# Block-diagonal input products and a new deal of the mixture over the steps of a recurrence

## The diff under test

It does five things. (1) Input products: the reverse direction's parts are also stored with the 8 steps of each block reversed (copies by ScalarE in `prepare`, two more stores per tile). The x tile then holds forward rows on partitions 0 to 63 and reverse rows on 64 to 127, and one product with a block-diagonal 128x128 weight makes a gate's part for both directions and all 16 images. (2) The biases of a block are one product instead of two. (3) The mixture's parts are dealt anew over 64 steps instead of 53; the base sum moves from GpSimd to VectorE, the second gelu of a pair moves to the next step, `h2` and `cs` get a second buffer, and the spread products stand in the step of the up products. (4) Up products are three products of fp16 parts instead of one in fp32; GpSimd makes the two parts of their operand. (5) The second layer's bias product is two in fp16 instead of one in fp32.

```diff
-AT_GATE, AT_GATED, AT_MIX, AT_SUM, AT_CENTER, AT_SQUARE, AT_MEAN = 3, 6, 7, 8, 8, 10, 11
-AT_VAR, AT_GUESS, AT_RSTD, AT_BASE, AT_ROUTE, AT_KEEP, AT_RANK, AT_CHOOSE = 13, 14, 14, 21, 22, 24, 26, 28
-AT_SHARE, AT_COMB, AT_TURN, AT_CT, AT_SPLIT, AT_B2 = 30, 30, 31, 32, 32, 37
-AT_UP = (33, 37, 41, 45)
-SPREAD, GELU, WEIGH, DOWN = 1, 2, (2, 4), 5
-AT_OUT = 52
+AT_GATE, AT_GATED, AT_MIX, AT_SUM, AT_CENTER, AT_SQUARE, AT_KEEP_CENTERED, AT_MEAN = 4, 6, 9, 10, 12, 14, 15, 17
+AT_DIFFER, AT_VAR, AT_GUESS, AT_NEWTON, AT_RESCALE, AT_NEWTON_2, AT_NORM = 5, 18, 19, 19, 23, 24, 26
+AT_ROUTE, AT_KEEP, AT_RANK, AT_CHOOSE, AT_BASE, AT_SHARE, AT_COMB = 29, 30, 30, 34, 38, 39, 39
+AT_TURN, AT_CT, AT_SPLIT, AT_B2 = 40, 42, 43, 48
+AT_UP = (47, 51, 55, 59)
+WEIGH, DOWN = (1, 2), 3
+AT_OUT = 63
...
@@ prepare @@
                 for dst, t in ((xparts[0], xa[u]), (xparts[1], xb[u]), (resid, res[u])):
+                    sp.dma_start(dst[:, at], t[:, 0:HB * nt]).then_inc(stored[u], 16)
+
+            def store_turned(tile, u, nt):
+                sp.wait_ge(turned, tile + 1)
+                at = bass.ds(tile * ROW, HB * nt)
+                for dst, t in ((turned_parts[0], xat[u]), (turned_parts[1], xbt[u])):
                     sp.dma_start(dst[:, at], t[:, 0:HB * nt]).then_inc(stored[u], 16)
...
+            def turn(n, u, nt):
+                act.wait_ge(done, n * Q + u + 1)
+                act.wait_ge(stored[u], n * 80 + 1)
+                for t, src in ((xat[u], xa[u]), (xbt[u], xb[u])):
+                    blocks = lambda x: x[:, 0:HB * nt].rearrange("p (n t b) -> p n t b", t=T8, b=HB)
+                    last = A(blocks(t), blocks(src)[:, :, ::-1, :], ACT.Copy)
+                last.then_inc(turned, 1)
...
@@ recur, loads and TensorE @@
                 for p in (0, 1):
-                    sp.dma_start(flat(x[:, u, 0, p]), xparts[p][:, bass.ds(k * (T * HB), T * HB)]).then_inc(x_loaded[u], 16)
-                    sp.dma_start(flat(x[:, u, 1, p]), xparts[p][:, bass.ds((NBLK - 1 - k) * (T * HB), T * HB)])\
-                        .then_inc(x_loaded[u], 16)
+                    for d, src, at in ((0, xparts[p], k), (1, LATER["turned_parts"][p], NBLK - 1 - k)):
+                        sp.dma_start(x[C * d:C * d + C, u, p].rearrange("c a t b -> c a (t b)"),
+                                     src.rearrange("(a c) s -> c a s", a=2)[:, :, bass.ds(at * (T * HB), T * HB)])\
+                            .then_inc(x_loaded[u], 16)
...
-        PROJ = [(g, d, hf, w, p) for g in range(3) for d in (0, 1) for hf in (0, 1)
-                for w, p in ((wi1, 0), (wi2, 0), (wi1, 1))]
+        PROJ = [(g, w, p) for g in range(3) for w, p in ((wi1, 0), (wi2, 0), (wi1, 1))]
+        PROJ_AT = [range(0), range(0, 1), range(1, 2), range(2, 3), range(3, 4), range(4, 5), range(5, 7), range(7, 9)]
...
-            def set_biases(u, i):
-                mm(G[u][:], ident_s[:], flat((bias1, bias2)[i][:]), start=i == 0)
+            def set_biases(u):
+                mm(G[u][:], bias_w[:], bias_at[:], start=True)
 
             def project(u, i):
-                g, d, hf, w, p = PROJ[i]
-                dst = (RZ[u][:, g] if g < 2 else NX[u][:, :, :, 1])[C * d:C * d + C, :, HB * hf:HB * hf + HB]
-                src = x[:, u, d, p]
-                return mm(dst, w[:, hf, d, g, :], src[:, ::-1, :] if d else src)
+                g, w, p = PROJ[i]
+                dst = RZ[u][:, g] if g < 2 else NX[u][:, :, :, 1]
+                return mm(dst.rearrange("p t (a b) -> p a t b", a=2), w[:, g].rearrange("p d c -> p (d c)"), x[:, u, p])
...
-                if more and j < 2:
-                    set_biases(1 - u, j)
-                if more and j == 2:
+                if more and j == 0:
+                    set_biases(1 - u)
+                if more and j == 1:
                     pe.wait_ge(x_loaded[1 - u], (i + 1 + u) * 64)
-                if more and j >= 2:
-                    n = len(PROJ) // (T - 2)
-                    for q in range(n * (j - 2), n * (j - 1)):
+                if more:
+                    for q in PROJ_AT[j]:
                         m = project(1 - u, q)
...
@@ recur, the mixture @@
-                        for a in (0, 1):
-                            last = mm(U[a][:, 0:TW], w_up[half[a], p].rearrange("p e c -> p (e c)"),
-                                      xn[(odd + FIRST + AT_UP[p] // IT) % 2][half[a], :])
+                        for k, (w, v) in enumerate(((w_up1, xn1), (w_up2, xn1), (w_up1, xn2))):
+                            for a in (0, 1):
+                                last = mm(U[a][:, 0:TW], w[half[a], p].rearrange("p e c -> p (e c)"), v[par][half[a], :],
+                                          start=k == 0, stop=k == 2)
                         last.then_inc(on["up_done"], 1)
-                    n = due(i, AT_UP[p] + SPREAD, j)
-                    if n is not None:
-                        if p == 0:
-                            pe.wait_ge(on["comb_split"], n + 1)
                         if p or not (isinstance(n, int) and n == 0):
                             pe.wait_ge(on["weighted"], n * NE + 2 * p)
                         for a in (0, 1):
-                            last = mm(W[:, TW * a:TW * a + TW], sel16[:, p, a, :], cs[:])
+                            last = mm(W[:, TW * a:TW * a + TW], sel16[:, p, a, :], cs[par][:])
                         last.then_inc(on["spread"], 1)
...
-                    mm(Y[:, 0:TW], bw[:], ct[:], stop=False)
+                    mm(Y[:, 0:TW], bw1[:], cs[parity(AT_B2, odd)][:], stop=False)
+                    mm(Y[:, 0:TW], bw2[:], cs[parity(AT_B2, odd)][:], start=False, stop=False)
...
                 for p in range(NP):
-                    n = due(i, AT_UP[p] + GELU, j)
-                    if n is not None:
-                        act.wait_ge(on["up_done"], n * NP + p + 1)
-                        if p or not (isinstance(n, int) and n == 0):
-                            act.wait_ge(on["weighted"], n * NE + 2 * p)
-                        for a in (0, 1):
-                            A(hg[a][:], U[a][:, 0:TW], ACT.Gelu, bias=b1[:, p:p + 1]).then_inc(on["gelu_done"], 1)
+                    for a in (0, 1):
+                        n = due(i, AT_UP[p] + WEIGH[a], j)
+                        if n is not None:
+                            act.wait_ge(on["up_done"], n * NP + p + 1)
+                            if p or not (isinstance(n, int) and n == 0):
+                                act.wait_ge(on["weighted"], n * NE + 2 * p - 1 + a)
+                            A(hg[a][:], U[a][:, 0:TW], ACT.Gelu, bias=b1[:, p:p + 1], scale=1.0 / YSCALE).then_inc(on["gelu_done"], 1)
...
+                    V.scalar_tensor_tensor(base[par][:], xn[par][:], 1.0 / HSCALE, h2[par][:], ALU.mult, ALU.add).then_inc(on["based"], 1)
...
+                    P.tensor_tensor(xn1[par][:], cen[:], rs[:], ALU.mult).then_inc(on["rounded"], 1)
+                    pool.wait_ge(on["normed"], n + 1)
+                    pool.wait_ge(on["rounded"], n + 1)
+                    P.tensor_tensor(xn2[par][:], xn[par][:], xn1[par][:], ALU.subtract).then_inc(on["halved"], 1)
...
-                    P.tensor_tensor(base[par][:], h2[:], xn[par][:], ALU.add).then_inc(on["based"], 1)
```

More of the change, by code:

```diff
@@ L639 @@
 NBLK = S // T8
+LATER = {}
 def prepare(nc, consts, tok, txt, xparts, resid):
+    turned_parts = [nc.dram_tensor(k, (128, HB * S), F16, kind="Internal").ap() for k in ("x_hi_turned", "x_lo_turned")]
+    LATER.update(turned_parts=turned_parts)
     Q = 4
@@ L658, in prepare @@
         x, sq, l1, l2, r1, r2, xs, res = (each(k) for k in ("x", "sq", "l1", "l2", "r1", "r2", "xs", "res"))
-        xa, xb = each("xa", F16), each("xb", F16)
+        xa, xb, xat, xbt = (each(k, F16) for k in ("xa", "xb", "xat", "xbt"))
         G = [ctx.enter_context(nc.psum_tensor(f"b_G{u}", [128, 512], F32)) for u in range(Q)]
@@ L745, in body @@
                     A(r2[u][:, 0:w], l2[u][:, 0:w], ACT.Exp, scale=-0.5).then_inc(rstd, 1)
-            tiles(act, body)
+            body(0, range(Q), GRID)
+            with nc.Fori(0, GRID // Q - 1, engines=[act.engine], hint_back_edge=True) as n:
+                body(n + 1, range(Q), GRID)
+            last = GRID // Q
+            for u in range(Q):
+                turn(last - 1, u, GRID)
+            body(last, (0,), NTXT)
+            turn(last, 0, NTXT)
         @block.vector
@@ L773, in _ @@
             tiles(dve, body)
-LATER = {}
 def gru(nc, consts, wih, whh, gvec, xparts, hist):
@@ L864, in recur @@
         fw, rv, res = mb("fw", [128, 2, IT, HB]), mb("rv", [128, 2, IT, HB]), mb("res", [128, 2, IT * HB])
-        gate, dif, both, mix, h2, sq, cen, var, rs, nw = (mb(k, [128, 2 * IT * HB]) for k in ("gate", "dif", "both", "mix", "h2", "sq", "cen", "var", "rs", "nw"))
-        xn, base = ([mb(f"{k}{u}", [128, 2 * IT * HB]) for u in (0, 1)] for k in ("xn", "base"))
```

(97 more changed lines are left out.)

116 lines of the change are left out of this document (69 added, 47 removed).

## The program it belongs to

```python
h = jnp.concatenate([h, txt], axis=1)                     # (16, 3168, 64)
h = h + attn(_layernorm(h))                               # layer norm, GRU forward and reverse, gate, out_w
h = h + ffn(_layernorm(h))                                # the mixture

xp = jnp.einsum('bsd,hd->bsh', x, w_ih) + b_ih            # the input products of the GRU
def step(h, xt):                                          # 3168 times, one after the other
    gh = h @ w_hh.T + b_hh
    r = jax.nn.sigmoid(xt[:, :H] + gh[:, :H])
    z = jax.nn.sigmoid(xt[:, H:2 * H] + gh[:, H:2 * H])
    n = jnp.tanh(xt[:, 2 * H:] + r * gh[:, 2 * H:])
    h_new = (1.0 - z) * n + z * h

for e in range(8):                                        # weight of an expert: softmax over the best two
    y = gelu(tokens @ w1[e] + b1[e], approximate=False) @ w2[e] + b2[e]
    out = out + combine[:, e:e + 1] * y
```

## The kernel as it stood

| | |
|---|---|
| time, median of 3 runs | 9527.81 us (9525.05 to 9577.73) |
| the profiled execution's own time | 9566.61 us |
| its span | 9564.8 us |
| TensorE busy | 8391.7 us (88%), 119232 matmuls |
| VectorE busy | 6636.1 us (69%) |
| ScalarE busy | 5174.0 us (54%) |
| GpSimd busy | 3064.2 us (32%) |
| granted TensorE clock, mean | 0.719 |

### Its profile

The page is one execution under the profiler, slowest core; times in us unless marked ns, Lnnn a source line. Parts: engine busy times, 40 slices in busy tenths (PEclk is TensorE's granted clock), DMA queues, the critical chain, the costliest instruction groups (busy, mean ns, idle before and its releaser), DMA issues.

```text
span 9564.8 us, 322815 instructions
## 1 busy us (share of the span) xinstructions
PE 8391.7 (88%) x119232; PEld 5548.5 (58%) x119232; DVE 6636.1 (69%) x30559; ACT 5174.0 (54%) x15379; POOL 3064.2 (32%) x3899
## 2 busy tenths in 40 slices
PE   7888888888887469999999999899999999999998
PEld 4555554555554136666666666666666666666665
DVE  6777776777776666666666666776767777676776
ACT  6777776777776334444444444444444444444444
POOL 4555554555554000000000000333434344343434
PEclk9999999999999655555555555666666666666665
DMA  0000000000001320000000000000000000000000
GB/s 22 12 12 12 12 12 14 19 20 20 19 20 29 102 59 10 11 11 10 11 11 10 10 11 12 23 21 21 22 22 22 21 21 22 22 22 21 21 21 20
DMA packets 593826, 195.54 MB, mean 20 GB/s; under 512 B 425152, under 2 KB 593008, under 8 KB 593280
## 3 DMA queue, kind: packets, MB, share of 16 engines
q1 hardware_dynamic: 593408, 189.11, 8.0%
HBM read 98.30 MB, written 90.57 MB: 20 GB/s over the span
## 4 chain that ended last, share of the span: by engine, by line
PE 46%; DVE 11%; ACT 3%; issue 2%; DMA 0%; DVEq 0%; SPq 0%; POOL 0%; POOLq 0%
PE g_G L1022 33%; PE m_Y L1090 4%; DVE g_pre_n L1294 4%; PE m_U L1090 4%; PE m_A L1090 4%; ACT g_rz L1187 3%; DVE g_zh L1300 2%; PE m_W L1090 1%; DVE g_zh L1303 1%; PE m_B L1090 1%; DVE g_zn L1305 1%; DVE g_zn L1308 1%; DVE g_zh L1301 1%; DVE m_cs L1366 1%; DVE g_zn L1306 0%
## 5 line engine op out<-in xcount | busy, mean ns | idle before, releaser
L1187 ACT ACTIVATE g_rz<-g_G 128x32 f32<-128x32 f32 x3168 | 632.4, 200 | 3232.6 <-PE g_G L1022 3230.0
L1022 PE MATMUL g_G<-g_zh,g_wz 128*128 128x16 f16 (+1 forms) x28503 | 1517.5, 181 | 381.1 <-DVE g_zh L1300 294.6
L1294 DVE TENSOR_TENSOR_SCAN g_pre_n<-g_rz,g_G 128x32 f32<-128x32 f32 x3168 | 699.0, 221 | 1622.9 <-ACT g_rz L1187 1573.7
L1022 PEld LDWEIGHTS g_G<-g_zh,g_wz 128*128 128x128 f16 x28503 | 1155.0, 105 | 1085.5 <-DVE g_zh L1300 766.0
L1022 PE MATMUL g_G<-g_zn,g_wh 128*128 128x16 f16 (+1 forms) x28503 | 1564.0, 180 | 113.0 <-DVE g_zn L1308 58.0
L1022 PE MATMUL g_G<-g_x,g_wi 128*64 128x64 f16 x14256 | 1424.3, 267 | 0.0
L1022 PEld LDWEIGHTS g_G<-g_x,g_wi 128*64 128x64 f16 x14256 | 1095.1, 157 | 489.0 <-issue 435.1
L1022 PEld LDWEIGHTS g_G<-g_zn,g_wh 128*128 128x128 f16 x28503 | 1167.5, 104 | 265.8 <-DVE g_zn L1308 92.4
L484 POOL TENSOR_TENSOR s<-s,mx 128x784 f32<-128x784 f32 x512 | 865.7, 1691 | 947.2 <-DVE mx L568 918.6
L1432 POOL TENSOR_TENSOR m_dif<-m_fw,m_rv 128x128 f32<-128x128 f32 x198 | 90.9, 459 | 3088.5 <-DMA m_rv<-hist 3088.5
L1189 ACT ACTIVATE g_omz<-g_rz,g_half_s 128x16 f32<-128x16 f32 x3168 | 975.0, 308 | 103.2
(11 more groups left out here) (219 smaller groups left out, 14631.5 us busy)
## 6 DMA issues: line engine op xcount, KB each, us to landing
hist<-g_h SPq DMA_DIRECT2D x396, 64.0 KB, 2.0
g_x<-x_hi SPq DMA_DIRECT2D x792, 16.0 KB, 1.7
g_x<-x_lo SPq DMA_DIRECT2D x792, 16.0 KB, 1.7
m_res<-resid SPq DMA_DIRECT2D x198, 64.0 KB, 1.8
m_rv<-hist SPq DMA_DIRECT2D x396, 32.0 KB, 2.0
m_fw<-hist SPq DMA_DIRECT2D x396, 32.0 KB, 2.0
out<-m_y SPq DMA_DIRECT2D x198, 64.0 KB, 1.6
tok<-xo SPq DMA_DIRECT2D x64, 196.0 KB, 2.0
```

The source lines that it names most:

```text
L1022: return nc.tensor.matmul(dst, a, b, start=start, stop=True, skip_group_check=True)
L1187: A(rz[:, :, :, 1], RZ[u][:, :, j, :], ACT.Tanh, scale=0.5 * unscale).then_inc(rz_ready, 1)
L1294: V.tensor_tensor_scan(pre_n[:].rearrange("p b e -> p (b e)"), rz[:, 0].rearrange("p b e -> p (b e)"), NX[u][:, j].rearrange("p b e -> p ( ...
```

## On the chip

Change in run time: -4.2%.

The changed kernel takes 9133.58 us (median of 4, 9123.63 to 9142.13) against 9526.43 us on the same chip: a ratio of 0.9577, 95% interval 0.9548 to 0.9606. The profiled execution took 9137.85 us, its span is 9136.0 us.

The account below looks back on a forecast made before the run. The serial chain was taken to bound the first 1600 steps, TensorE (91% busy) the last 1568. 9528 - 490 (98 tiles at 5.0 us) + 35 (copies 30, drain 5) gave about 9075 us, range 8850 to 9320 us.

Parts of the forecast that it names:

- 0.7 us more for the even deal: Last 1568 steps: extra gain per tile, 0.7 us, mostly ScalarE and VectorE parts no longer holding a step up in pairs.
- The input products: Last 1568 steps: block-diagonal products stream half the columns, freeing about 3.4 us of TensorE a tile.
- 1.0 us by the single bias product: Last 1568 steps: one bias product instead of two frees 1.0 us of TensorE a tile.
- 4.3 of 5.4 us on the path: Last 1568 steps: of 5.4 us TensorE time freed a tile, 4.3 us shortens it, as some falls into gaps.
- The rival of the prediction: Last 1568 steps: clock falls from 0.66 to 0.50, GpSimd's parts delay VectorE, about 9600 us; no chance of its own given.
- 12 us of mixture products a tile: Last 1568 steps, slower case: some 12 us of mixture products grow by a third, about 4 us, at the lower clock.
- The fp16 up products and the second layer's bias product: Last 1568 steps: up products in three fp16 parts and the fp16 bias product free about 1.0 us a tile.
- in that sum: Last 1568 steps: VectorE's one added part and GpSimd's two were counted within the per-tile gain, without separate sizes.
- The first 1600 steps: Recurrence without the mixture: no gain expected, as input products lie in the chain's gaps; 1.55 us a step.
- The reversed copies: Stage before the recurrence: five stores instead of three in some 200 us, costing about 30 us.
- The drain: End of the kernel, after the recurrence: 5 us longer.
- 490 us forecast for the last 1568 steps: Steps with the mixture: 98 tiles of 16 steps, each 5.0 us shorter, gain 490 us.

## Review

### Why the prediction was right in its sum and wrong in its terms

The forecast was 9075 us, 453 us less than the kernel before. Measured were 9134 us, 393 us less.

**The main cause is the deal; the freed columns come second.** With the new deal alone the kernel took 9257.73 us against 9569.58 us on its chip, ratio 0.9676, where the whole change has 0.9577. With the block-diagonal input products, the single bias product and the reversed copies alone it took 9353.64 us, ratio 0.9776. Of a tile of 16 steps with the mixture, 36.3 us before and 31.7 us after, the deal alone takes off 3.4 us, the products alone 2.25 us, both 4.3 us, and with the fp16 up products 4.6 us. The two overlap: after the products the deal is worth 2.1 us, after the deal the products are worth 0.95 us.

**The step that failed: "0.7 us more for the even deal".** The prediction gave as its reason that ScalarE and VectorE parts no longer hold a step up in pairs, and set this on top of the freed products. It measured 2.1 us on top of the products and 3.4 us alone, three to five times as much. The prediction read TensorE as one full budget, 91% busy. But each step has a gap of its own, and a gap that is not used is lost. Counting the steps of an iteration from place 0 to 15, in the kernel before those at places 9, 10, 12 and 13 took 1.54 to 1.71 us, at or near the floor of 1.55 us, while those at 0, 6 and 7 took 3.0 to 3.2 us: ahead of 6 stood an up pair and the second layer's bias product, ahead of 7 router products, a spread pair and a down pair. With one large part per step those two fell from 3.16 to 2.40 us and from 3.10 to 2.14 us by the deal alone. Place 0 fell from 3.04 to 1.91 us. There VectorE's split of the mixing weights, which read two operands in SBUF and stood ahead of the next scan, took 820 ns in two tiles of three, those in which a GpSimd instruction was already running, and 415 ns in the others; the new one reads one operand from PSUM, has no GpSimd instruction beside it and takes 414 ns. Not every place gained: 4 and 8 rose by 0.8 and 0.5 us, and 15 stays at 2.8 us. That these parts were crowded could have been read from the constants of the deal, taken modulo 16, beside the steps' lengths.

How the 3.4 us divide was not tried. The run carries the whole new deal, with the second layer's bias product in fp16, whose busy time fell from 1.0 to 0.5 us a tile, and its granted clock was 0.71 instead of 0.66, which by the slope between its own tiles (9.8 us per 1.0) is some 0.5 us (an estimate). The lengths by place say where the time went; that the crowding is the reason is argued from them.

**The input products: the prediction freed 3.4 us by them and 1.0 us by the single bias product, which at its 4.3 of 5.4 us on the path, 80%, makes 3.5 us.** With them alone the tile got 2.25 us shorter, on top of the deal only 0.95 us. Two things took the rest. The crowding is shared: a step that the deal had already relieved can't be relieved again. And the clock: in the kernel with the deal alone the mean clock was 0.71, with the products added 0.53. At 0.52 the deal's own tiles take 34.7 us, against 32.0 us with the products at 0.53, so like for like they are worth 2.7 us, still short of the 3.5 us; the difference between 34.7 us and the deal's mean of 32.9 us, 1.8 us, is what the clock took back, if its tiles can be compared so. The Trainium skill, "TensorE: Matmul & The Clock Gate", section "What's actually happening", says that the default state is throttled and activity releases the throttle. The traces agree in direction: with 3328 columns fewer a tile (2304 of input products, 1024 of biases) 0.66 fell to 0.57 in one pair of kernels and 0.71 to 0.53 in the other, and 2048 columns of products by zero weights added to the changed kernel raised 0.56 to 0.60. Columns are not all of it: without GpSimd's two added parts the same products in a shorter tile ran at 0.59.

**The rival of the prediction: with fewer columns the clock falls to 0.50, the mixture's products grow by some 4 us a tile, and the time rises to about 9600 us.** Part of the mechanism came (0.66 to 0.56), the time did not. Its 12 us of mixture products a tile don't come out of the trace of the kernel before, whose groups add up to 17 us of busy time. In the changed kernel the clock is little of what the steps wait for. With the added products by zero weights and 0.60 the ratio was 0.9546, its interval overlapping that of 0.9577, and between the tiles of that kernel, at 0.55 to 0.75, the length hangs on the clock by 0 to 2 us per 1.0, depending on where the tiles are cut. How much a full clock would bring was not tried; the 9.8 us per 1.0 of the kernel with the deal alone did not carry over.

**The fp16 up products and the second layer's bias product: 1.0 us freed by the prediction, at 80% 0.8 us on the path.** The fp16 up products gain nothing that can be told: without them the ratio is 0.9585, with them 0.9577. With GpSimd's two added parts cut to one column the tile is 31.14 us, against 31.98 us without fp16 up products, so TensorE's part of the bargain is about 0.8 us for the up products alone, and GpSimd's 0.72 us parts take 0.58 us of it back. The prediction had counted GpSimd's parts "in that sum" with no price of their own. What the bias product brought is part of the deal's 3.4 us and was not measured by itself.

**The terms off the last 1568 steps.** The first 1600 steps were forecast to stay, and did (1.551 and 1.550 us a step), though TensorE's busy time there fell by 18%. The reversed copies were put at 30 us, for a stage of some 200 us. The stage that normalizes the tokens is longer than that: its first product stands at 3081 us before and at 3078 us after, not at 3240 us, and its last instruction at 3459 and 3473 us. It took 378 us in each of three kernels without the copies and 393 to 396 us in five with them, so the copies cost 14 to 18 us, 18 us in the pair of traces compared. Of these, 3.8 us are hidden because the stage started that much earlier (in the eight kernels, which do not differ up to there, it starts anywhere from 3073 to 3095 us) and 2.5 us by a shorter way from its end to the first scan, which leaves 11.8 us. TensorE waited for the loads of tokens for 104 us of 200 before and 113 us after, and ScalarE had room (82.7 us busy of 200 before, 103.9 after). The drain was put at 5 us longer and was 6.7.

So 490 us forecast for the last 1568 steps stand beside 446 us by the traces, or some 410 us if the 36 us by which the medians differ less are all taken from there. That 9075 us came near 9134 us is in part luck: a term three to five times too small, the deal, stood beside a term too large, the products, 3.5 us against 2.25 us alone and 0.95 us on top, and GpSimd's parts stood at nothing and cost 0.58 us.

### What to carry to other kernels

Where side work is dealt into the gaps of a serial chain, the length of each step by its place in the period is the view to make first: a mean busy share of 91% hid steps at the floor beside steps at twice the floor, and evening them out was worth more (3.4 us of 36.3) than taking half the columns of the input products and one of two bias products off the bottleneck (2.25 us). Gains of the two kinds do not add up (4.3 us together), so price the second on top of the first. A part given to GpSimd can cost time though GpSimd is half idle, where it meets the small VectorE instructions of the chain: two parts of 0.72 us cost 0.58 us a tile.

### What the runs showed of the hardware

**GpSimd holds VectorE to the end of its instruction.** In 90 tiles of the last 1568 steps of the changed kernel 1187 of 8640 small VectorE instructions of the state's update (the six that make its fp16 parts) took over 300 ns instead of 150 to 176 ns, 13 a tile, and every one ended within about 0.1 us of the end of a GpSimd instruction. In the kernel before it is 1040, all of them too. Summed, the excess is 5.3 us a tile, not all of it on the path, where the tile stands 6.9 us above its floor of 24.8 us. A longer instruction, the split of the mixing weights in the kernel before, took 820 ns where a GpSimd instruction of 612 ns had started 70 ns ahead of it, and 415 ns where it started 12 to 16 ns ahead of one, which then took 0.99 us instead of 0.75 us. The Trainium skill, "SBUF — State Buffer", section "SBUF: two separate sides", calls the pair that the two engines share an exclusive lock, held for the whole instruction, against VectorE operations with two SBUF inputs among others, when the GpSimd instruction reads SBUF. The trace agrees: an instruction over 16 columns that took 0.71 us instead of 176 ns beside a GpSimd one of 0.72 us is a subtraction of two SBUF tiles, and the scan, one of whose inputs is in PSUM, stays at 221 ns on average in every kernel.

**The same instructions, two lengths.** In the kernel with the deal alone one tile took 29.8 us at a granted clock of 1.00 and another 34.8 us at 0.52, within 165 us of each other. Over all its tiles that is 9.8 us per 1.0 of clock. In the changed kernel with 2048 added columns a tile it was 0.3 us per 1.0, and at most 2.0 us when the tiles are cut at another step. What a granted clock is worth depended on the schedule.
